# Expert rows gathered three blocks ahead, routing tables in single-pass products, weight splitting from unit 17

## The edit

In `block_steps` the rows of block j+5 are issued after turn j+2 and before lower j, in place of those of j+3 after lower j; rows 3 and 4 follow turns 0 and 1. `xs` keeps its three buffers. `OS` and the tables of tokens and gates become fp32r; `OS` is made by two operations of 16 columns each in place of 32, and the token product may begin its first half after the first of them. The gates become a high and a low part, two products on VectorE, and one matrix product of 80 columns in place of 40, whose halves are added. The gates' work moves ahead of the token table, and the experts' indices behind it. The side steps do the 48 sizes first and the 96 weights' parts behind them.

```diff
     def side_load(self, n):
-        if n < 96:
-            return "part", self.ins["moe_w"][128 * (n // 12):...]
+        if n < 48:
+            return "size", self.ins[self.FFN1[n // 16]][n // 4 % 4][:, n % 4, :]
         if n < 144:
-            i = n - 96
-            return "size", self.ins[self.FFN1[i // 16]][i // 4 % 4][:, i % 4, :]
+            i = n - 48
+            return "part", self.ins["moe_w"][128 * (i // 12):...]
...
         for j in range(3):
             yield "rows", j
         yield "turn", 0
+        yield "rows", 3
         yield "upper", 0
         yield "gates", 0
         yield "turn", 1
+        yield "rows", 4
...
             if j + 2 < NBLK:
                 yield "turn", j + 2
+            if j + 5 < NBLK:
+                yield "rows", j + 5
             yield "lower", j
             if j + 2 < NBLK:
                 yield "wdown", j + 2
-            if j + 3 < NBLK:
-                yield "rows", j + 3
...
-        for n in ("OB", "OT", "OW"):
-            sb(n, [128, 2 * NT, 40], F32)
+        sb("OB", [128, 2 * NT, 40], F32)
+        sb("OX", [128, 2, 2 * NT, 40], F32R)
...
-        pool.tt(w["OT"][:], w["OB"][:], number, ALU.mult).then_inc(S["pool_one"], 1)
+        pool.tt(w["OX"][:, 0, :, :], w["OB"][:], number, ALU.mult).then_inc(S["pool_one"], 1)
...
-        pe.wait_ge(S["dve_one"], ONE["eoh"])
         for i in range(2 * NT):
-            m = pe.mm(banks[3][:, 0:40], w["OS"][:, i, :], w["OT"][:, i, :], i == 0, i == 2 * NT - 1)
+            pe.wait_ge(S["dve_one"], ONE["eoh"] + i // NT)
+            m = pe.mm(banks[3][:, 0:40], w["OS"][:, i, :], w["OX"][:, 0, i, :], i == 0, i == 2 * NT - 1)
...
-                    m = pe.mm(banks[7][:, 0:40], w["OS"][:, i, :], w["OW"][:, i, :], i == 0, i == 2 * NT - 1)
+                    m = pe.mm(banks[7][:, 0:80], w["OS"][:, i, :], w["OX"][:, :, i, :], i == 0, i == 2 * NT - 1)
...
-        for i in range(2 * NT):
-            m = dve.ts(w["OS"][:, i, :], w["io"][:], pb[:, 0, i:i + 1], None, ALU.is_equal)
-        m.then_inc(S["dve_one"], 1)
+        for k in range(2):
+            place = pb[:, 0, NT * k:NT * k + NT].unsqueeze(2).to_broadcast([128, NT, 128])
+            dve.tt(w["OS"][:, NT * k:NT * k + NT, :], w["io"][:].unsqueeze(1).to_broadcast([128, NT, 128]), place, ALU.is_equal
+                   ).then_inc(S["dve_one"], 1)
...
+        a = rt(dve.copy(w["gh"][:], gates))
+        dve.wait_ge(S["rt"], a)
+        rt(dve.tt(gates, gates, w["gh"][:].bitcast(F32), ALU.subtract))
...
-        dve.tt(w["OW"][:], w["OB"][:], gates, ALU.mult).then_inc(S["dve_one"], 1)
+        for k, part in enumerate((w["gh"][:].bitcast(F32), gates)):
+            m = dve.tt(w["OX"][:, k, :, :], w["OB"][:], part.unsqueeze(2).to_broadcast([128, 2 * NT, 40]), ALU.mult)
+        m.then_inc(S["dve_one"], 1)
...
                 rt(dve.copy(w["gate"][:], banks[7][:, 0:40]))
+                dve.wait_ge(S["rt"], count[0])
+                rt(dve.tt(w["gate"][:], w["gate"][:], banks[7][:, 40:80], ALU.add))
```

More of the change, by code:

```diff
@@ L29 @@
     "elt": 1, "ecount": 2, "etab": 3, "ewt": 4, "vdp": 5, "tsum": 6, "clt": 7, "cgate": 8,
-    "ones": 1, "anym": 2, "mrow": 3, "onesb": 4, "erl": 5, "erlo": 6, "evar": 7, "edl": 8, "oa": 9, "first": 10, "eplace": 11, "eob": 12, "eoh": 13, "known": 14, "tokens": 15, "eow": 16, "vdd": 17, "gqk": 18, "crl": 19, "cwl": 20, "cprob": 21, "ccc": 22,
+    "ones": 1, "anym": 2, "mrow": 3, "onesb": 4, "erl": 5, "erlo": 6, "evar": 7, "edl": 8, "oa": 9, "first": 10, "eplace": 11, "eob": 12, "eoh": 13, "tokens": 15, "known": 16, "eow": 17, "vdd": 18, "gqk": 19, "crl": 20, "cwl": 21, "cprob": 22, "ccc": 23,
     "iota": 1, "ers": 2, "tri": 4, "places": 5, "eot": 6, "ready1": 7, "ready2": 8, "mfl": 9,
@@ L421, in side_load @@
     def side_load(self, n):
-        if n < 96:
-            return "part", self.ins["moe_w"][128 * (n // 12):128 * (n // 12) + 128, 512 * (n % 12):512 * (n % 12) + 512]
+        if n < 48:
+            return "size", self.ins[self.FFN1[n // 16]][n // 4 % 4][:, n % 4, :]
         if n < 144:
-            i = n - 96
-            return "size", self.ins[self.FFN1[i // 16]][i // 4 % 4][:, i % 4, :]
+            i = n - 48
+            return "part", self.ins["moe_w"][128 * (i // 12):128 * (i // 12) + 128, 512 * (i % 12):512 * (i % 12) + 512]
         i = n - 144
@@ L434, in side_done @@
         if kind == "part":
-            e.wait_ge(S["n_lok"], n + 1)
+            e.wait_ge(S["n_lok"], n - 47)
         if kind == "size":
-            e.wait_ge(S["size"], n - 95)
+            e.wait_ge(S["size"], n + 1)
         if kind == "factor":
@@ L448, in sp_side @@
         if kind == "part":
-            e, c = n // 12, n % 12
+            e, c = (n - 48) // 12, (n - 48) % 12
             o = 512 * c if c < 8 else 8192 + 512 * (c - 8)
@@ L464, in act_side @@
         if kind == "part":
-            act.wait_ge(S[f"xs{n % 2}"], 32 * (n // 2))
+            act.wait_ge(S[f"xs{n % 2}"], 32 * ((n - 48) // 2))
             act.acopy(w["shi"][:, n % 2, :], raw).then_inc(S["n_hik"], 1)
         if kind == "size":
-            act.act(raw, raw, ACT.Abs, accum_out=self.s48[:, n - 96:n - 95]).then_inc(S["size"], 1)
+            act.act(raw, raw, ACT.Abs, accum_out=self.s48[:, n:n + 1]).then_inc(S["size"], 1)
     def pool_side(self, pool, n):
@@ L473, in pool_side @@
         if kind == "part":
-            pool.wait_ge(S["n_hik"], n + 1)
-            pool.wait_ge(S[f"xs{n % 2}"], 32 * (n // 2))
+            pool.wait_ge(S["n_hik"], n - 47)
+            pool.wait_ge(S[f"xs{n % 2}"], 32 * ((n - 48) // 2))
             pool.tt(w["slo"][:, n % 2, :], raw, w["shi"][:, n % 2, :].bitcast(F32), ALU.subtract).then_inc(S["n_lok"], 1)
@@ L1001, in expert_tiles @@
         sb("pb", [128, 2, 2 * NT], F32)
-        sb("tf", [128, 40], F32)
-        w["OS"] = self.at("eOS", [128, 2 * NT, 128], F32, self.xl_at + 16384)
+        sb("gh", [128, 2 * NT], F32R)
+        sb("tf", [1, 1], F32)
+        w["OS"] = self.at("eOS", [128, 2 * NT, 128], F32R, self.xl_at + 16384)
         stand(self.xn_at, self.xn_at + 4096)
@@ L1314, in dve_experts @@
         dve.tt(w["OB"][:], w["jio"][:].unsqueeze(1).to_broadcast([128, 2 * NT, 40]), column, ALU.is_equal).then_inc(S["dve_one"], 1)
-        for i in range(2 * NT):
-            m = dve.ts(w["OS"][:, i, :], w["io"][:], pb[:, 0, i:i + 1], None, ALU.is_equal)
-        m.then_inc(S["dve_one"], 1)
+        for k in range(2):
+            place = pb[:, 0, NT * k:NT * k + NT].unsqueeze(2).to_broadcast([128, NT, 128])
+            dve.tt(w["OS"][:, NT * k:NT * k + NT, :], w["io"][:].unsqueeze(1).to_broadcast([128, NT, 128]), place, ALU.is_equal
+                   ).then_inc(S["dve_one"], 1)
+        dve.wait_ge(S["load_b"], ONE["esc"])
+        for k in range(2):
+            a = rt(dve.tt(tm[:], oh[:, k, :, :], w["esc"][:].unsqueeze(1).to_broadcast([128, NT, 8]), ALU.mult))
+            dve.wait_ge(S["rt"], a)
+            a = rt(dve.red(sm[:, 11, :], tm[:], ALU.add))
+            dve.wait_ge(S["rt"], a)
+            a = rt(dve.tt(sm[:, 6 + k, :], sm[:, 6 + k, :], sm[:, 11, :], ALU.mult))
+        gates = sm[:, 6:8, :].rearrange("p k t -> p (k t)")
+        dve.wait_ge(S["rt"], a)
+        a = rt(dve.copy(w["gh"][:], gates))
+        dve.wait_ge(S["rt"], a)
+        rt(dve.tt(gates, gates, w["gh"][:].bitcast(F32), ALU.subtract))
+        tab = banks[3][:, 0:40]
+        dve.wait_ge(S["pe_one"], ONE["etab"])
+        a = rt(dve.ts(w["tok"][:], tab, 1.0, 0.0, ALU.subtract, ALU.max))
+        dve.wait_ge(S["rt"], a)
+        dve.e.tensor_scalar(w["tok"][:], w["tok"][:], T - 1, None, ALU.bitwise_and).then_inc(S["dve_one"], 1)
+        rt(dve.copy(w["row"][:], tab))
         r0 = lambda k: eb[:, k, :]
```

## The computation

```python
def _L0_ffn_ref(x, router_logits, gating_einsum, linear, per_expert_scale, router_scale):
    ...
    _, choices = jax.lax.approx_max_k(logits32, k=2)          # 2 of 8 experts for each of 2048 tokens
    ...
    sorted_xs = x_flat[xs_indices, :]                         # rows in order of expert
    gate_out = jax.lax.ragged_dot(sorted_xs, w_gate, group_sizes=tokens_per_expert)
    activation = jax.nn.gelu(gate_out[:, 0, :]) * gate_out[:, 1, :]
    expert_outputs = jax.lax.ragged_dot(activation, linear, group_sizes=tokens_per_expert)
    expert_outputs = expert_outputs * per_expert_scale[expert_indices, None]
    out = expert_outputs[xs_reverse_argsort].reshape((G, S, k, -1))
    return jnp.einsum('blkd,blk->bld', out, combine_weights)
```

## Where the time went without the edit

| | |
|---|---|
| median of 3 runs | 4046.4 us (4042.22 to 4051.93) |
| profiled execution | 4050.0 us, span 4048.3 us |
| mean granted TensorE clock | 0.94 |
| busy, share of the span | PE 88%, PEld 70%, DVE 61%, ACT 39%, POOL 32% |
| layer 0's attention | 0 to about 850 us |
| routing | to about 942 us |
| expert blocks | about 942 to 1424 us |

### One profiled run, no edit

How to read it: one execution, slowest core, us unless ns; L and a number is a source line. 1 busy time by engine, 2 the same in 40 slices (tenths; PEclk the granted TensorE clock), 3 DMA queues, 4 the chain that set the end, 5 groups by cost and what they waited for, 6 DMA issues and landing times.

```text
span 4048.3 us, 62283 instructions
## 1 busy us (share of the span) xinstructions
PE 3545.7 (88%) x23666; PEld 2851.2 (70%) x23666; DVE 2467.8 (61%) x4725; ACT 1567.5 (39%) x3367; POOL 1282.4 (32%) x1204
## 2 busy tenths in 40 slices
PE   5999999967888848998799969998779999999875
PEld 5788888846666625665799835554578999999854
DVE  6777777762222237886644446666566777777658
ACT  2444554331111105554222225555145555555431
POOL 1233201201123147773222235665422222222212
PEclk9899999987889979999899979999989999999987
DMA  4566523113444220000200010000000000000001
GB/s 143 169 208 207 187 78 98 50 48 125 164 154 167 107 78 25 26 16 5 84 32 11 1 35 3 4 3 14 14 17 17 17 17 17 17 17 7 1 14 42
DMA packets 94405, 246.55 MB, mean 61 GB/s; under 512 B 14368, under 2 KB 18592, under 8 KB 89248
## 3 DMA queue, kind: packets, MB, share of 16 engines
q1 hardware_dynamic: 87872, 222.12, 15.9%
q0 software_dynamic: 6240, 20.45, 1.4%
HBM read 364.95 MB, written 70.52 MB: 108 GB/s over the span
## 4 chain that ended last, share of the span: by engine, by line
PE 35%; DVE 7%; issue 3%; POOL 2%; ACT 2%; DMA 1%; SPq 0%; DVEq 0%; POOLq 0%; ACTq 0%
PE banks L94 31%; PE banks L193 4%; DVE cWK L2649 1%; DVE cm L2647 1%; ACT P L68 1%; POOL rs L77 1%; DVE xn L82 0%; DVE XL L77 0%; POOL kst L77 0%; DVE X L77 0%; POOL X L77 0%; DVE st L230 0%; DVE P L81 0%; DVE PL L77 0%; ACT nkT L71 0%
## 5 line engine op out<-in xcount | busy, mean ns | idle before, releaser
L77 DVE TENSOR_TENSOR X<-X,banks 128x512 f32<-128x512 f32 x352 | 240.2, 684 | 159.5 <-PE banks L94 159.5
L88 DVE TENSOR_REDUCE nmx<-banks 128x4 f32<-128x1024 f32 (+2 forms) x256 | 239.3, 956 | 158.5 <-PE banks L94 155.4
L94 PE MATMUL banks<-XH,wqh 128*128 128x256 f32 x1024 | 290.5, 284 | 0.0
L94 PE MATMUL banks<-XL,wqh 128*128 128x256 f32 x1024 | 284.4, 278 | 0.0
L94 PE MATMUL banks<-XH,wql 128*128 128x256 f32 x1024 | 283.8, 277 | 0.0
L94 PE MATMUL banks<-XH,tT 128*128 128x256 f32 x1024 | 245.8, 284 | 14.0 <-issue 6.6
L94 PE MATMUL banks<-XL,tT 128*128 128x256 f32 x1024 | 244.6, 283 | 0.0
L68 ACT ACTIVATE nPT<-banks 128x1024 f32<-128x1024 f32 x192 | 195.8, 1020 | 110.4 <-PE banks L94 108.6
L94 PE MATMUL banks<-woh,OH 128*128 128x512 f32 x512 | 221.7, 433 | 11.6 <-DVE OL L77 9.2
L77 POOL TENSOR_TENSOR slo<-sraw,shi 128x512 fp32r<-128x512 f32 x96 | 124.7, 1299 | 328.0 <-ACT shi L71 328.0
L68 ACT ACTIVATE P<-banks,nb,qst 128x256 f32<-128x256 f32 x256 | 141.2, 561 | 190.5 <-DVE nb L77 190.5
(11 more groups left out here) (388 smaller groups left out, 10569.4 us busy)
## 6 DMA issues: line engine op xcount, KB each, us to landing
WU<-expert_parts SPq DMA_DIRECT2D x39, 4096.0 KB
WD<-expert_parts SPq DMA_DIRECT2D x39, 2048.0 KB
sraw<-in_moe_w SPq DMA_DIRECT2D x96, 256.0 KB, 3.4
expert_parts<-shi SPq DMA_DIRECT2D x96, 256.0 KB
expert_parts<-slo SPq DMA_DIRECT2D x96, 256.0 KB
wqr<-in_L_xattn_Wq SPq DMA_DIRECT2D x16, 512.0 KB, 4.0
wor<-in_L_xattn_Wo SPq DMA_DIRECT2D x16, 512.0 KB, 4.8
sraw<-in_L_ffn_factors SPq DMA_DIRECT2D x32, 256.0 KB, 3.1
```

The lines of the kernel that those rows point to most:

```text
L77: return self.e.tensor_tensor(out, a, b, op)
L88: return self.e.tensor_reduce(out, a, AX.X, op, **kw)
L94: return self.e.matmul(out, l, r, start=start, stop=stop, skip_group_check=skip)
```

## Measured

New time over old: 0.9679, so faster.

The changed kernel took 3920.35 us (median, 3915.45 to 3922.11) against 4049.16 us for the kernel before: a ratio of 0.9679, 95% interval 0.9656 to 0.9701. The forecast was 3944 us.

The account below looks back on a forecast made before the run. TensorE was taken to set the expert stage's pace, interrupted by the gather of a block's rows. Sum: 73.5 + 24 + 9 + 3 + 2 - 9 = about 102 us, so 4046 becomes 3944 us; range 3917 to 3976 us.

Parts of the forecast that it names:

- The waits: Expert stage: nearly all 73.5 us of TensorE's waits for gathered rows go; seven changes of expert may cost 9 us.
- The clock: Expert stage: of an estimated 34 us lost to TensorE's slow clock, 24 us come back once the waits go.
- Routing: Ahead of the first gather: wide comparisons and single passes bring it 10 us earlier, less 1 us for gate products.
- The gates' product: The gate table, 10.53 us before the change, should lose 3 us.
- The weights' parts: Moved into a stage where TensorE is 100% busy; given a gain of 2 us.
- The rival named in the prediction: Expert stage: at seven changes denser blocks outrun the load by 18 us, clock stays low: about 4085 us; slower 0.02.

## Review

### Why the prediction was right, and where its terms were off

The main cause is the late gather of a block's rows: TensorE was ready for a block before its rows had landed. With the gather issued earlier and nothing else changed, the kernel took 3954.7 us against 4053.4 us: 98.7 of the 128.8 us that the whole change brought. The prediction named this cause, said that the waits for rows would go, and named what would come back. The measured 3920 us lie within its range of 3917 to 3976, near its lower end; the 3944 us were 24 us too many, as most of its gains were put too low. These are the terms:

- **The waits.** The prediction took 73.5 us of waits for rows as gained and 9 us of waits for expert weights as given back, net 64.5. TensorE's idle time in the block stage fell by 63.7 us. The waits for rows went, except the first block's, and waits for expert weights rose from 1.0 to 14.7 us, so 5 us more came back than the 9 forecast. The traffic of loads is behind the long waits, which the prediction did not say; it used the weights only for the price. Of the 73.5 us, 64.0 stood in fifteen waits of over 3 us. With the same late gather but no weights loaded after the first expert's, fourteen of them were gone, and the one left (4.4 us) belongs to a gather that was issued just behind the loads of the next layer's attention weights. The changed kernel's gathers landed in up to 12.9 us, and in at most 4.1 us when it loaded one expert's weights only. The page "DMA: Bandwidth & Descriptors" of the Trainium skill, section "Queues, rings and completion order", says that each DMA engine takes turns between the queues that have work for it; a gather held up beside a 4 MB load agrees, and no row here shows the turns themselves.
- **The clock.** The prediction counted 24 us for TensorE's slow clock behind the long waits, and this was about right. When the kernel before loaded one expert's weights only, its gathers as late as ever, TensorE's busy time in the block stage fell by 25.5 us for the same work (1 us of it in the gates' product), while the granted clock rose from 0.90 to 0.97.
- **A term that was missing: stopping and starting.** The sum counted a wait at its listed length. At a turn with a short wait, one of 0.34 us stretched the way from a block's last product with the up weights to the next one with the down weights from 0.59 to 1.59 us; 0.46 us of that are listed as work. The kernel before with one expert's weights (late gather, clock 0.97) and the kernel before with the earlier gather alone (clock 0.97 as well) do the same work, but TensorE is busy 12.8 us longer in the first. Its 32 waits for rows behind the first block's would make some 15 us at 0.46 us each, as an estimate, so stopping and starting accounts for about all of it. This is the largest omission inside the blocks.
- **Routing.** The prediction gave 10 us, less 1 for two gate operations on VectorE. It brought 11.1 us, and the gate operations cost nothing. VectorE's one-hot matrices got less cheap than thought (6.63 us for two operations, where thirty-two took 8.46): 6.8 us came from half the passes and 4.1 us from the product's earlier start, as it no longer waits for all the matrices.
- **The gates' product.** The prediction gave 3 us. It took 3.66 us in place of 10.53: 6.9 us. Half the passes explain about 3.7 us of it (32 at 114 ns, as an estimate); the rest goes with the granted clock, 0.67 during the product before and 1.00 after.
- **The weights' parts.** The prediction gave 2 us for splitting the experts' weights later in attention. This step failed. Its ground was that TensorE is 100% busy where the parts now fall, which says that the move harms nothing there; it overlooked what leaving does in the first units, where the layer norm's operations took 941 ns in the mean beside GpSimd's subtractions and 540 without them, and TensorE's clock stood at 0.74. With that order alone changed, the kernel was 14.4 us faster by the medians (9 to 20 by the interval). In the pair of profiles the first one-hot sum came only 8.6 us earlier; its time wanders by up to 7 us between traces of one order (895.5 to 902.5 us in the old, 888.0 to 894.0 in the new), so one pair can't size it.

The earlier gather (98.7 us) and the order of the side steps (14.4) leave 15.7 us of the 128.8 for the tables; their rows show 11.1 + 6.9 = 18.0 us. The tables were not run alone, and the medians of the kernel before that the three differences start from lie 4 us apart, so this share is argued and not measured.

The rival named in the prediction, that denser blocks would outrun each weight load by 18 us, did not come: the longest wait for weights is 3.1 us. Nor is the lead of three blocks needed: with all else of the change kept and the gathers just one block earlier than before, the kernel took 3916.9 us, with 7.4 us of waits for weights in place of 14.7 and one wait of 4.9 us for rows.

### What to carry to other kernels

Where an engine waits a little for the same transfer in every round, count besides the wait what it costs to run empty and start again, and look at whether the long waits fall together with some other transfer: lead time should be sized by the landing under that traffic, not by the median. A step's place in a program list is not its time: an engine reaches it as soon as its own earlier steps are issued. Work that is moved off a stretch can gain more there than it costs where it goes.

### What the runs showed of the hardware

- A gather of 128 rows landed in 3.3 us (median) in the changed kernel when no weights were loaded after the first expert's, and in up to 12.9 us when every change of expert loaded 4 MB and more; with the earlier gather alone the longest landing was 13.9 us.
- VectorE's operations with a tensor and per-partition scalars (128 x 512) took 1.39 us in four cases and 0.78 us in a fifth where a subtraction of GpSimd (1.27 us) overlapped them, and 0.53 us in the four where none did, with the DMA engines busy all the same. In routing, two comparisons that I would put at 2.4 us each (an estimate from 1.49 us for 1280 elements) took 6.63 us together while GpSimd's product of 2.34 us took 4.31: about what the three take one behind the other. The page "SBUF — State Buffer" of the Trainium skill, section "Who interferes with whom", says that the two engines share a pair of ports that one instruction holds until it ends; the trace agrees in both cases: the operation of 1.39 us that began at 102.40 us ended 0.28 us behind the subtraction.
- A pass of TensorE for the one-hot products took 216 to 219 ns at the lower clock (granted 0.50) whether it was one of two per product or the only one (13.85 us for 64, 7.02 us for 32), so here the number of passes set the price. With 80 columns at a granted clock of 1.00 it took 114 ns.
